# Layer 2 scored by first halves, then second halves of a pair, with the next half's product placed between leaky step and maximum

### Which function is being tuned?

```python
# layer 1 (graph layer, 48 tiles of 128 rows) gives x, 6144 x 128; then
h = jnp.maximum(_layernorm(x, axis=-1), 0.0)
H = h @ W.T + b                      # 6144 x 128
s = H @ a_s                          # 6144 x 1
r = H @ a_r                          # 6144 x 1
e = jax.nn.leaky_relu(A * s + A * r.T, negative_slope=0.2)   # 6144 x 6144
masked = jnp.where(A > 0, e, -9e15)
att = jax.nn.softmax(masked, axis=1)
x = x + att @ H
```

### What does the change do?

On all engines the four halves of a pair are taken in the order first half of both tiles, then second half of both. On VectorE the product of the next half stands between leaky step and maximum of the present one; the maximum of a second half starts from that of the first one, which replaces the reduction over the two. ScalarE's list is ordered anew: a step makes the mask of the next half, evacuates a unit, and takes the exponential of the half three before the present one, then relu and evacuations. TensorE's list keeps its order; unit 0 now waits for the first two exponentials of its pair, unit 6 for all four. The core of the diff (the first rows, kept apart, are left out):

```diff
 # block.scalar
+            def step(i, h, first=False, fresh=False, masked=False, ahead=True):
+                q = 2 * i + h // 4 - 1
+                v = 3 * (h % 4)
+                if ahead and not masked:
+                    masks(i, h + 1)
+                if not (first and v == 0):
+                    evacuate1(q, v - 1, first)
+                exps(i, h - 3, fresh)
+                if v == 0:
+                    if ahead:
+                        relus(i, h + 1)
+                    evacuate1(q, 0, first)
+                else:
+                    evacuate1(q, v, first)
+                    if ahead:
+                        relus(i, h + 1)
+                evacuate1(q, v + 1, first)
+                if v == 0 and not first:
+                    copy_sums(q - 1, h // 4 % 2)
...
+            with act.Fori(1, NI - 1) as i:
+                for h in range(3, HALVES + 3):
+                    step(i, h)
 # order of the halves
+        def half_at(i, h):
+            h, i = h % HALVES, i + h // HALVES
+            return i, 2 * (h // 4) + h % 2, h % 4 // 2      # i, slot, half
 # block.tensor
-                    pe.wait_ge(exp_done, 2 * (c + 1) if first else 2 * (2 * q + 1) + c + 1)
+                    pe.wait_ge(exp_done, 4 * q + 2 * (c + 1))
...
-                            add_r(n, (v // 3 + 1) % 2)
+                            add_r(n, (v // 3 + 1) % 4 // 2)
 # block.vector
             def score_max(i, h):
...
                 vec.wait_ge(score_vec.sem, score_vec.at(n - EH, "leaky"))
+                if c:
+                    vec.wait_ge(half_max, n - 1)
                 met(vec)
-                vec.tensor_tensor_reduce(half, half, mask[buf][:], 1.0, LOWEST, ALU.subtract, ALU.max,
-                                         maxes[:, s, c:c + 1]).then_inc(half_max, 1)
+                vec.tensor_tensor_reduce(half, half, mask[h % 4][:], 1.0, maxes[:, s, 0:1] if c else LOWEST, ALU.subtract,
+                                         ALU.max, maxes[:, s, c:c + 1]).then_inc(half_max, 1)
...
+            def row_max(i, h):
+                n = HALVES * i + h
+                _, s, c = half_at(i, h)
+                vec.wait_ge(half_max, n + 1)
+                vec.tensor_scalar(negmax[:, s:s + 1], maxes[:, s, c:c + 1], -1.0 / UNIT, None, ALU.mult).then_inc(max_ready, 1)
...
-            def step(i, s, first):
-                q = 2 * i + s // 2 - 2
-                score(i, s, 0)
-                score(i, s, 1)
-                if s % 2 == 0 and not first:
-                    finish(q, s // 2)
-                row_max(i, s)
+            def step(i, h, first=False, ahead=True):
+                score_leaky(i, h)
+                if ahead:
+                    score_product(i, h + 1)
+                score_max(i, h)
+                if h % 4 == 1 and not first:
+                    finish(2 * i + h // 4 - 2, h // 4)
+                if h % 4 >= 2:
+                    row_max(i, h)
```

More of the change, by code:

```diff
@@ L319, in start_of @@
             return e * (NG - SUPER) * UG // (NG - 1)
[L321 to L328, removed]
+        HALVES = 2 * SLOTS1
+        def half_at(i, h):
+            h, i = h % HALVES, i + h // HALVES
+            return i, 2 * (h // 4) + h % 2, h % 4 // 2
         block = ctx.enter_context(nc.Block())
@@ L521, in seed_next, with masks @@
                     load_carry(g + 1)
-            def masks(i, s, c):
-                i, s = at_slot(i, s)
-                n = nth(i, s, c)
+            def masks(i, h):
+                n = HALVES * i + h
+                i, s, c = half_at(i, h)
                 act.wait_ge(half_full[s][c], 16 * len(LOADS[c]) * (i + 1))
@@ L529, in masks @@
                     act.wait_ge(half_max, n - 3)
-                buf = n % 4 if isinstance(n, int) else (2 * s + c) % 4
-                act.activation(mask[buf][:], slot[s][:, c * HALF:(c + 1) * HALF], ACT.Relu,
+                act.activation(mask[h % 4][:], slot[s][:, c * HALF:(c + 1) * HALF], ACT.Relu,
                                scale=STEEP, bias=ones[:]).then_inc(mask_ready, 1)
@@ L536, in epilogue @@
                 if g == NG - 2:
-                    masks(0, 0, 1)
-                    masks(0, 1, 1)
+                    masks(0, 2)
+                    masks(0, 3)
                 ln_seed(epi_act, epi_vec, g, "out", estat)
@@ L563, in _, with relus @@
                 if NG - 4 <= g < NG - 2:
-                    masks(0, g - (NG - 4), 0)
+                    masks(0, g - (NG - 4))
             copy_acc(NG - 1)
-            def relus(i, s, c):
-                i, s = at_slot(i, s)
-                n = nth(i, s, c)
+            def relus(i, h):
+                n = HALVES * i + h
+                i, s, c = half_at(i, h)
                 act.wait_ge(leaky_opened, n - EH + 1)
@@ L575, in relus, with exps @@
                                bias=s08_col[:, bass.ds(SLOTS1 * i + s, 1)]).then_inc(relu_ready, 1)
-            def exps(i, s, c, first):
-                i, s = at_slot(i, s)
+            def exps(i, h, fresh=False):
+                q = 2 * i + h // 4
+                i, s, c = half_at(i, h)
                 act.wait_ge(max_ready, SLOTS1 * i + s + 1)
-                if c == 0 and not first:
-                    act.wait_ge(fin_vec.sem, fin_vec.at(2 * i + s // 2 - 2, "total"))
+                if h % 4 == 0 and not fresh:
+                    act.wait_ge(fin_vec.sem, fin_vec.at(q - 2, "total"))
                 half = slot[s][:, c * HALF:(c + 1) * HALF]
@@ L585, in exps, with evacuate1 @@
                                accum_out=sums[:, s, c:c + 1]).then_inc(exp_done, 1)
-            def evacuate1(i, s, v, first):
-                i, s = at_slot(i, s)
-                n = (2 * i + s // 2) * VU + v
+            def evacuate1(q, v, first=False):
+                n = q * VU + v
                 act.wait_ge(probs_turned, n + 1)
@@ L600, in copy_sums @@
                 act.activation(oT, acc1[qs], ACT.Copy).then_inc(sums_copied, 1)
[L602 to L614, removed]
-                    if ahead:
[L616 to L620, removed]
+            def step(i, h, first=False, fresh=False, masked=False, ahead=True):
[7 more added lines that the diff above has]
+                if v == 0:
+                    if ahead:
+                        relus(i, h + 1)
[7 more added lines that the diff above has]
+                    copy_sums(q - 1, h // 4 % 2)
             last = NG - 1
             epi_exp(last)
-            masks(0, 2, 0)
+            masks(0, EH)
             ln_seed(epi_act, epi_vec, last, "out", estat)
-            relus(0, 2, 0)
-            masks(0, 2, 1)
+            relus(0, EH)
+            masks(0, EH + 1)
             seed_next(last)
@@ L631, in _ @@
             epi_r(last)
[L632 to L637, removed]
-            with act.Fori(1, NI - 1) as i:
[L639 to L644, removed]
+            exps(0, 0, True)
+            for h in range(EH, HALVES + 3):
+                step(0, h, first=h < HALVES, fresh=True, masked=h == EH)
+            with act.Fori(1, NI - 1) as i:
+                for h in range(3, HALVES + 3):
+                    step(i, h)
+            for h in range(3, HALVES + 3):
+                step(NI - 1, h, ahead=h + 1 < HALVES)
+            for v in range(VU - 4, VU):
+                evacuate1(NQ - 1, v)
             copy_sums(NQ - 1, 1)
@@ L1115, in early_piece @@
             def early_piece(s, c, part, a, b, at):
-                n = nth(0, s, c)
+                n = s + EARLY * c
                 cols = slice(a, b)
@@ L1156, in _, with score_product @@
                     early_piece(g - NG + 4, 0, 0, 0, HALF, g - NG + 4).then_inc(half_max, 1)
-            def score_product(i, s, c):
-                n = nth(i, s, c)
+            def score_product(i, h):
+                n = HALVES * i + h
+                i, s, c = half_at(i, h)
                 cols = slice(c * HALF + LW, (c + 1) * HALF)
@@ L1166, in score_product, with score_leaky @@
                                          slot[s][:, cols], ALU.add, ALU.mult).then_inc(score_vec.sem, 1)
-            def score_leaky(i, s, c):
-                n = nth(i, s, c)
+            def score_leaky(i, h):
+                n = HALVES * i + h
+                i, s, c = half_at(i, h)
                 first, rest = (slot[s][:, c * HALF:c * HALF + LW], slot[s][:, c * HALF + LW:(c + 1) * HALF])
@@ L1177, in score_leaky, with score_max, early_row @@
                 vec.scalar_tensor_tensor(rest, rest, SLOPE, rest, ALU.mult, ALU.max).then_inc(score_vec.sem, 1)
-            def score_max(i, s, c):
-                n = nth(i, s, c)
+            def score_max(i, h):
+                n = HALVES * i + h
+                i, s, c = half_at(i, h)
                 half = slot[s][:, c * HALF:(c + 1) * HALF]
-                buf = n % 4 if isinstance(n, int) else (2 * s + c) % 4
                 vec.wait_ge(score_vec.sem, score_vec.at(n - EH, "leaky"))
+                if c:
+                    vec.wait_ge(half_max, n - 1)
```

(25 more changed lines are left out.)

### What did one profiled run look like?

The page is one execution under the profiler, slowest core; times in us unless marked ns, Lnnn a source line. Parts: engine busy times, 40 slices in busy tenths (PEclk is TensorE's granted clock), DMA queues, the critical chain, the costliest instruction groups (busy, mean ns, idle before and its releaser), DMA issues.

```text
span 1599.3 us, 19924 instructions
## 1 busy us (share of the span) xinstructions
PE 1473.9 (92%) x6685; PEld 1051.3 (66%) x6685; DVE 1244.7 (78%) x1923; ACT 1016.4 (64%) x961; POOL 1.7 (0%) x11
## 2 busy tenths in 40 slices
PE   5999999999999985699999999999999999999998
PEld 3555444444444442578787878787878787778787
DVE  5666455544443669999999999999999999999990
ACT  3333100000010222799999999999999999999984
POOL 0000000000000000000000000000000000000000
PEclk9999999999999998799999999999999999999999
DMA  7998888888899777244444444444444454544410
GB/s 249 309 302 294 310 304 314 304 312 309 315 355 382 268 254 244 86 162 165 165 164 164 164 164 164 166 166 165 173 166 173 166 173 166 171 167 170 166 35 11
DMA packets 113611, 338.07 MB, mean 211 GB/s; under 512 B 8864, under 2 KB 58016, under 8 KB 95136
## 3 DMA queue, kind: packets, MB, share of 16 engines
q1 hardware_dynamic: 81888, 312.36, 56.0%
q10 hardware_dynamic: 31680, 25.17, 4.8%
HBM read 321.77 MB, written 15.73 MB: 211 GB/s over the span
## 4 chain that ended last, share of the span: by engine, by line
PE 39%; ACT 23%; issue 19%; DVE 16%; DMA 2%; ACTq 1%; DVEq 0%
PE psum L697 19%; PE psum L808 11%; ACT mask L531 10%; ACT probT L594 6%; PE psum L799 4%; ACT psum L574 2%; DVE stage L1177 2%; DMA scratch<-in_x_dram 2%; ACT stage L584 1%; DVE moments L853 1%; PE psum L778 1%; DVE scratch L1041 1%; ACT scratch L469 1%; ACT early L584 1%; DVE scratch L998 1%
## 5 line engine op out<-in xcount | busy, mean ns | idle before, releaser
L808 PE MATMUL psum<-probT,feats 128*128 128x256 f32 x2304 | 559.8, 386 | 60.5 <-ACT probT L594 60.1
L697 PE MATMUL psum<-ring_mem,gated 128*128 128x512 f32 x1152 | 511.1, 596 | 0.9 <-DVE gated L988 0.9
L808 PEld LDWEIGHTS psum<-probT,feats 128*128 128x128 f32 x2304 | 414.9, 190 | 133.6 <-ACT probT L594 87.2
L697 PEld LDWEIGHTS psum<-ring_mem,gated 128*128 128x128 f32 x1152 | 217.9, 192 | 249.1 <-issue 245.8
L594 ACT ACTIVATE probT<-psum 128x1024 f32<-128x1024 f32 x288 | 293.2, 1018 | 16.9 <-PE psum L799 16.9
L1186 DVE CUSTOM_DVE_ANT_0 stage<-stage,mask 128x3072 f32<-128x3072 f32 x48 | 161.2, 3359 | 9.1 <-DVE stage L1177 9.1
L799 PE MATMUL psum<-ident,early 128*128 128x128 f32 x1152 | 151.4, 275 | 8.1 <-ACT early L584 8.1
L1186 DVE CUSTOM_DVE_ANT_0 early<-early,mask 128x3072 f32<-128x3072 f32 x44 | 147.8, 3359 | 9.8 <-DVE early L1177 9.8
L799 PEld LDWEIGHTS psum<-ident,early 128*128 128x128 f32 x1152 | 134.6, 141 | 27.7 <-issue 12.0
L799 PE MATMUL psum<-ident,stage 128*128 128x128 f32 x1152 | 149.7, 273 | 1.5 <-ACT stage L584 1.5
L584 ACT ACTIVATE early<-early,negmax 128x3072 f32<-128x3072 f32 x48 | 137.3, 2860 | 15.1 <-DVE negmax L1198 14.7
(11 more groups left out here) (115 smaller groups left out, 1093.2 us busy)
## 6 DMA issues: line engine op xcount, KB each, us to landing
ring_mem<-in_adj_cols_dram SPq DMA_DIRECT2D x144, 1024.0 KB, 5.8
early<-in_adj_dram SPq DMA_DIRECT2D x72, 768.0 KB, 5.6
stage<-in_adj_dram SPq DMA_DIRECT2D x72, 768.0 KB, 5.6
early<-in_adj_dram SPq DMA_DIRECT2D x72, 256.0 KB, 3.1
stage<-in_adj_dram SPq DMA_DIRECT2D x72, 256.0 KB, 3.1
scratch<-carry ACTq DMA_DIRECT2D x12, 768.0 KB, 8.2
carry<-scratch ACTq DMA_DIRECT2D x12, 512.0 KB, 6.9
scratch<-in_x_dram SPq DMA_DIRECT2D x12, 256.0 KB, 8.6
```

What stands on the lines that cost most here:

```text
L697: mm = pe.matmul(acc0[g % 3], gated[:, c * CB + j, :], slot0[:, j, :], start=c == 0 and j == 0, stop=c == NC - 1 and j == CB - 1)
L808: mm = pe.matmul(acc1[qs], feats[:, blk, :], probT[v % 2][:, j * 2 * P:(j + 1) * 2 * P], start=blk == 0, stop=blk == NT - 1)
```

### How long did it take before?

| | before |
|---|---|
| median of 3 runs | 1599.49 us (1598.91 to 1600.77) |
| profiled execution, time | 1601.04 us |
| its span | 1599.3 us |
| granted TensorE clock, mean | 0.986 |
| busy: PE, DVE, ACT | 1473.9, 1244.7, 1016.4 us |
| L808, gather, 128x256 | x2304, mean 386 ns |
| L594, evacuation of a unit, 128x1024 | x288, mean 1018 ns |
| L531, mask, and L584, exponential, 128x3072 | mean 2852 and 2861 ns |
| L574, relu term into PSUM, 128x1024 | mean 1121 ns |
| L1186, maximum, 128x3072 | mean 3359 ns |

### What did the forecast say?

ScalarE and TensorE in turn were to set layer 2's pace: 37.7 + 3.5 + 2.6 = 43.8 us a pair against 39.5. Over 23 pairs that is 99 us more, so 1698 us, range 1665 to 1722 us.

### Faster or slower?

The kernel now needs 10.8% more time.

The changed kernel takes 1772.24 us (median of 4 runs, 1769.48 to 1773.77) against 1600.07 us before: 1.1076 times as long, 95% interval 1.1062 to 1.1091. That is slower, as forecast, but 74 us beyond the 1698 us forecast and outside the range.

A forecast was written before the change was run, and what follows sets the result against it.

The forecast's parts named there:

- the chain's price: Layer 2, units 0 and 6: ScalarE waits 3.4 us from exponential's end to opening's end; 3.5 and 2.6 us a pair.
- VectorE's saving: Layer 2, VectorE: gaps before four maxima and two reductions go, about 1.4 us a pair, but off the path.
- this other side: Layer 2: waits fall into ScalarE's slack, VectorE stays the pace; 23 x 1.4 us saved, 1567 us; chance of faster 0.05.

### Why was the prediction right in direction and short in size?

- **Main cause.** The change makes the kernel slower because the two of twelve units of a pair at which TensorE waits for exponentials (the first of each half, units 0 and 6) now come right behind the exponential that they wait for, and ScalarE has at most one evacuation between that exponential and a relu that needs what TensorE does behind the unit. ScalarE, which works in order, stands idle for the round trip, 9.0 us of a pair of 47 us. With those two units transposing data that is there long before (their part of the attention sum is left out), and all else as changed, the kernel took 1564.6 us instead of 1772.2: the two waits cost 208 us, against 34 us that the rest of the change saves. Of the 208 us, 67 are the lower clock's, as below, and about 140 the round trips at full clock. The kernel before was not run with its own units freed; there ScalarE waited only 1.9 us in 810 for TensorE.
- **Right: where the waits are.** The forecast read from the new lists that the relu at the seam between two pairs would wait for unit 0, a gather and the opening of the next PSUM tile behind it, and that evacuation and relu at the middle of a pair (unit 6) would wait too. The changed kernel shows 125.9 us of relus waiting for the opening and 29.1 us of evacuations waiting for transposes in 810 us, and neither wait existed there before in more than 1.9 us.
- **Right: their size at full clock.** 3.5 and 2.6 us a pair were forecast, 43.8 us for a pair and 1698 us in all. With TensorE kept busy by 24 transposes that nobody reads ahead of each of those units, the clock was 1.00, the waits came to 3.6 + 2.4 = 6.0 us a pair, from one copy of the sums to another it was 44.1 us a pair, and the kernel took 1704.8 us.
- **Wrong: the chain's price was taken at full clock throughout.** The step that failed is the size of the two waits in the sum 37.7 + 3.5 + 2.6 = 43.8 us a pair, where 37.7 is ScalarE's own work, 3.5 its wait at the seam and 2.6 its wait in the middle of a pair. Both waits rest on "from the end of the exponential at 1127.99 to the end of the opening at 1131.43, 3.4 us", which was read from a stretch with a granted clock of 1.00; TensorE's idle time in the new order was not asked about. In the changed kernel the two waits measured 5.0 us (seam) and 4.2 us (middle) a pair, so a pair took 47.0 us. TensorE is idle for up to 3.5 us ahead of unit 0 and 3.1 us ahead of unit 6; at 17 of the 22 seams between pairs, and at all 17 middles from 750 to 1560 us, the chain behind the idle stretch was longer. At a seam of the longer kind the clock fell to the lower of its two levels for some 3 us, the gather in the chain took 3.45 us instead of 1.89, and the relu waited 5.3 us instead of 3.6, at most 6.3; in the middle evacuation and relu waited 3.8 to 5.4 us together instead of 2.4. So the middle gave at least as much of the miss as the seam. Keeping TensorE busy took 67 us off, nearly the whole 74 us by which the forecast fell short. The Trainium skill, "TensorE: Matmul & The Clock Gate", section "Part 1: The HAM clock gate (the "warmup" mystery)", says that "the default state is throttled, and activity releases the throttle"; the trace agrees, with 1.00 granted before, 0.50 after the idle stretch and 1.00 again with the work that followed. Of the cold start of a kernel, the Trainium skill says in the same section of "TensorE: Matmul & The Clock Gate" that "the ramp penalty is <1% of a typical kernel span"; here the drop is no single start but recurs at the pair's rhythm, and it cost 67 of 1772 us, 3.8%.
- **Right: VectorE's saving is real and off the path.** The gap ahead of the maximum went from 0.19 us to none and the reduction is gone. A small part is given back: a maximum that starts from the one before it takes 3413 ns against 3351. In the changed kernel VectorE waits 155 us in 810 for the relu term, so nothing of the saving reached the end. With both waits gone, a pair took 37.8 us against 39.5, and the kernel 34 us less than before; the forecast had put this other side at 1.4 us a pair and 1567 us.
- **Why the mask stands where it does.** With the mask put back behind the exponential the kernel took 1736.4 us: the product, moved ahead of the maximum, then waits for the mask, and the exponential ahead of that mask waits for a maximum. So the early product asks for an early mask, and with the mask moved away little was left to fill the round trip. Another order of ScalarE's list that serves both was not run.

### What carries over to other kernels?

When one in-order engine hands work to another and needs the answer, count what stands between the hand-over and the first instruction that needs anything the other engine has queued behind it; moving the opening alone, or the mask alone, only moved the wait. Where the new order leaves TensorE idle for microseconds at a stretch, price the chain behind the idle stretch at the lower clock too. A test that feeds the waiting unit with data long there, and leaves all lists alone, prices such a wait cleanly, the lower clock that it brings included.

### What did the runs show of the hardware?

- An idle stretch of 3.47 us of TensorE did not always bring the lower clock: before 1212 us in the changed kernel it did, before 1307 us it did not, in the same execution and with the same work around it. In the same kernel an idle stretch of 3.07 us ahead of unit 6 was followed by a longer chain each time from 750 to 1560 us.
- The clock could fall on either side of the restart. At the seam of 1212.12 us it fell about 1 us after the work had begun again; at that of 975.54 us it was already down to a mean of 0.64 from 974 to 975 us, with TensorE idle, and the first unit behind it took 1.96 us instead of 1.09.
- 24 transposes of 128x128 that nobody reads, 2.78 us of work each time, shortened the kernel by 67 us when they stood ahead of units 0 and 6 in every pair but the first, in time that TensorE spent waiting: the clock from 750 to 1560 us was 1.00 with them and 0.93 without.
